# VectorE instead of ScalarE for the f16 high halves of the last 24 units of each attention

**Trace summary.** The page is one execution under the profiler, slowest core; times in us unless marked ns, Lnnn a source line. Parts: engine busy times, 40 slices in busy tenths (PEclk is TensorE's granted clock), DMA queues, the critical chain, the costliest instruction groups (busy, mean ns, idle before and its releaser), DMA issues. The chain is left out here.

```text
span 2516.2 us, 49528 instructions
## 1 busy us (share of the span) xinstructions
PE 2268.0 (90%) x18732; PEld 1822.3 (72%) x18732; DVE 1752.5 (70%) x3397; ACT 1419.6 (56%) x2467; POOL 996.6 (40%) x963
## 2 busy tenths in 40 slices
PE   6979999999999986989999999999964888988886
PEld 3548888888888864568888888888752655655554
DVE  6865767777686767846686776777643777777775
ACT  3444666666666663445666666666643555554553
POOL 1121445444454451112454454544442344344432
PEclk8989999999999987989999999999986999999998
DMA  3000010010010022000010011001023222333410
GB/s 106 26 26 10 2 35 18 18 35 18 19 35 18 25 69 75 26 17 10 1 35 18 18 35 34 19 18 35 18 76 84 78 66 74 97 95 92 103 33 22
DMA packets 85468, 103.22 MB, mean 41 GB/s; under 512 B 28429, under 2 KB 63510, under 8 KB 85228
## 3 DMA queue, kind: packets, MB, share of 16 engines
q1 hardware_dynamic: 71708, 69.65, 9.6%
q0 software_dynamic: 13376, 30.34, 4.4%
q10 hardware_dynamic: 144, 0.02, 0.0%
HBM read 59.14 MB, written 45.21 MB: 41 GB/s over the span
## 5 line engine op out<-in xcount | busy, mean ns | idle before, releaser
L686 PE MATMUL ps<-arena 128*128 128x256 f16 (+4 forms) x3136 | 895.1, 285 | 68.7 <-DVE arena L1896 36.1
L687 PE MATMUL ps<-arena 128*128 128x256 f16 (+4 forms) x3136 | 894.6, 285 | 0.0
L688 PE MATMUL ps<-arena 128*128 128x256 f16 (+4 forms) x3136 | 894.4, 285 | 0.0
L994 POOL TENSOR_TENSOR arena<-arena 128x512 f16<-128x512 f32 x512 | 558.0, 1093 | 694.0 <-ACT arena L1037 685.9
L1026 ACT ACTIVATE arena<-ps 128x512 f32<-128x512 f32 x512 | 305.5, 597 | 505.1 <-PE ps L688 500.4
L1223 PE MATMUL ps<-arena 128*128 128x257 f16 x2048 | 563.2, 275 | 11.1 <-ACTq L716 11.1
L1225 PE MATMUL ps<-arena 128*128 128x257 f16 x2048 | 560.1, 273 | 0.0
L1224 PE MATMUL ps<-arena 128*128 128x256 f16 x2048 | 559.7, 273 | 0.0
L1088 DVE TENSOR_TENSOR arena<-ps,arena 128x512 f32<-128x512 f32 x480 | 330.4, 688 | 287.5 <-ACT arena L1026 285.7
L686 PEld LDWEIGHTS ps<-arena 128*128 128x128 f16 (+1 forms) x3136 | 308.1, 98 | 172.7 <-issue 58.6
L1031 ACT ACTIVATE arena<-arena,score 128x512 f32<-128x512 f32 x512 | 365.3, 714 | 3.5 <-DVE arena L1076 3.2
(11 more groups left out here) (264 smaller groups left out, 2588.8 us busy)
## 6 DMA issues: line engine op xcount, KB each, us to landing
token_rows<-arena SPq DMA_DIRECT2D x16, 1026.0 KB
arena<-in_L_ffn_w SPq DMA_DIRECT2D x16, 1024.0 KB, 12.8
arena<-in_xT SPq DMA_DIRECT2D x16, 512.0 KB, 4.4
residual_rows<-arena SPq DMA_DIRECT2D x16, 512.0 KB, 2.9
arena<-residual_rows SPq DMA_DIRECT2D x16, 512.0 KB, 4.4
out_tokens<-arena SPq DMA_DIRECT2D x16, 512.0 KB
arena<-token_rows,arena POOLq DMA_INDIRECT x88, 3.9
out_tokens<-arena POOLq DMA_INDIRECT x88, 2.6
```

The lines of the kernel that those rows point to most:

```text
L686: nc.tensor.matmul(out, x_hi, y_hi, start=start and i == 0, stop=False)
L687: nc.tensor.matmul(out, x_hi, y_lo, start=False, stop=False)
L688: last = nc.tensor.matmul(out, x_lo, y_hi, start=False, stop=stop and i == len(parts) - 1)
L994: pool.tensor_tensor(g.pl[:, v % RING], kept(g, v), g.ph[:, v % RING], ALU.subtract).then_inc(s.p_lo2, 1)
```

**Timings so far.**

- median of 3 runs: 2521.26 us (2517.06 to 2521.91)
- profiled execution: its time, its span: 2517.9 us, 2516.2 us
- busy share PE, DVE, ACT, POOL: 90%, 70%, 56%, 40%
- high half on ScalarE, L1037: 619 ns, 512 in all
- exponential on ScalarE, L1031: 714 ns, 512 in all
- subtraction of the shift on VectorE, L1076: 683 ns, 512 in all
- low half on GpSimd, L994: 1093 ns, 512 in all
- value product of a unit, L1223 to L1225: 12 matmuls, starting 0.11 us apart in the drain

**Computes.**

```python
h = tokenizer(x)                                  # (2, 4096, 256)
h = concat([cls_tok, h], axis=1)                  # 4097 tokens
a = layernorm(h)
Q, K, V = a @ Wq + bq, a @ Wk + bk, a @ Wv + bv
weights = softmax(Q @ K.T / sqrt(256), axis=-1)
h = h + weights @ V
h = h + experts(layernorm(h))                     # top 1 of 8, with capacity
```

**Modification.** For steps whose unit t - 26 is 232 or more, ScalarE no longer makes the high half. VectorE makes it with the same waits, at the same step of its own program, between the subtraction of unit t - 22 and the epilogue work of the step. That is 24 units in each of the two batches, at steps 258 to 281. `tok_conv` keeps its place between steps 278 and 279.

```diff
+LATE = TOTAL - LEAD + 5
@@ att_scalar
-    if 0 <= t - LEAD + 3 < TOTAL:
+    if 0 <= t - LEAD + 3 < LATE:
         high(t - LEAD + 3)
@@ att_vector
+    def high(v):
+
+        dve.wait_ge(s.raised, z.V + v + 1)
+        dve.wait_ge(s.p_hi2, z.V + v)
+        dve.wait_ge(s.pv, z.V + v - RING + 1)
+        nc.vector.tensor_copy(g.ph[:, v % RING], kept(g, v)).then_inc(s.p_hi2, 1)
@@
     if 0 <= t - LEAD + 7 < TOTAL:
         subtract(t - LEAD + 7)
+    if LATE <= t - LEAD + 3 < TOTAL:
+        high(t - LEAD + 3)
```

**Effect.** New time over old: 1.0062, so slower.

The changed kernel took 2535.47 us, the median of five runs (2531.4 to 2538.69); the kernel before took 2521.17 us (2517.06 to 2521.91). The ratio is 1.0062, 95% interval 1.005 to 1.0073: 14.3 us slower. The profiled execution spans 2533.7 us against 2516.2, that is 17.5 us more, because the profiled run of before was among its fastest. One line was added ahead of most of the program and nine more ahead of the value products, so L410 of before is L411 now, L422 is L423, L453 is L454, L714 is L715, L994 is L995, L1031 is L1032, L1076 is L1077 and L1225 is L1235; the new high half is L1096.

The account below looks back on a forecast made before the run. The prediction held that ScalarE does not bound the drains, its high halves waiting for TensorE, and that VectorE's order adds time. 7.5 + 2.5 = 10 us, less 1.5 us slack, gave 2530 us, 8 times in 10 between 2522 and 2538 us.

Parts of the forecast that it names:

- ScalarE does not bound the drains: In both images' drains, ScalarE's high halves wait for TensorE, so taking 0.62 us a unit off ScalarE buys next to nothing.
- The last three high halves stand behind the taps: First image's drain: units 253 to 255 wait behind VectorE's 12 taps, moving the last product and tokenizer by about 7.5 us.
- The later routing result delays the store: Three high halves before the routing result delay the store and TensorE's awaited evacuation: 1 to 1.5 us each batch, some 2.5 us.
- Slack in the tokenizer: Tokenizer after the drain: its slack absorbs part of the delay, so 1.5 us is taken off the sum.
- The strongest way to the other side: Tokenizer work and slack swallow the late values, and freed ScalarE brings copies and convolution inputs forward: about 2515 us.

**Why the prediction was right in direction and range, and its sum too small.**

The main cause of the measured 14.3 us: in the drain of the first image, VectorE runs the twelve convolution taps of the second image (9.7 us) ahead of the high halves of the last three units. TensorE's next work in its program, the value products of these units, needs them, so it ran dry for 6.8 us and then worked about 20 of the last 36 matmuls of the drain at half clock. With only these three high halves moved to VectorE the kernel was already 10.9 us slower (ratio 1.0043, 1.0027 to 1.0058); with the taps placed behind them and all 24 still on VectorE it was 3.3 us slower (ratio 1.0014, 1.0003 to 1.0024).

**ScalarE does not bound the drains, so freeing it buys next to nothing: right for the time, with a small gain that was not foreseen.** ScalarE lost 26 us of busy time, and at the end of the first drain it now sat idle for 14.6 us waiting for the last value product, where it had waited 1.6 us. But TensorE's one wait for VectorE between the evacuations of blocks 13 and 14 (a product that spreads the shift of the last block over the partitions) fell from 5.0 and 5.4 us in the two images to 3.7 us in both, and was 3.7 to 4.0 us in every trace and image with 21 or all 24 units moved and 5.0 to 5.4 us in every one with none or only the last three. VectorE makes its input in a chain of small operations, and some of these ran faster; why they did was not tested.

**The last three high halves stand behind the taps and delay the last product, and all tokenizer work behind it, by 7.5 us: right mechanism, the term mis-sized.** It had the taps end near 946 us, then one high half, three low halves of 1.1 us each and a product of 1.3 us, with the last product at 951 us. The taps ended at 950.9 us and the last evacuation began at 958.9 us, 15.2 us later than before, of which 13.7 us arose behind the evacuation of block 14. With these three units alone moved, the time between the last two evacuations of the first image grew from 31.4 to 41.4 us, 10.0 us. Two parts of the sum were off:
- The start of the taps. They were to start a microsecond earlier than before, at about 935.4 us, and started at 941.2 us. The input that ScalarE evacuates for them (`tok_start`) came 4.3 us later than before, and the high half of one more unit, which waited for TensorE until 940.8 us, stood ahead of them. The taps themselves were shorter, 9.7 us for 11.0. In all their end was 4.9 us later than forecast.
- The way from the taps to the last product: 7.9 us for 5.0. VectorE's copy and GpSimd's low half take turns, so the low halves started 1.45 us apart (951.61, 953.05, 954.51 us) and not 1.1. And TensorE's clock was low: it had been idle for 6.8 us, the granted clock behind that was 0.50 (1.2 GHz), and the last 36 matmuls took 5.98 us, not 3.96. The third low half ended at 955.6 us and a product at full clock takes 1.3 us, so by estimate 1.8 us of the delay is the clock's, as the last product was over at 958.7 us and not at 956.9. The Trainium skill has this in "TensorE: Matmul & The Clock Gate", Part 1, "What's actually happening": the array falls back to 1.2 GHz when it has been idle, and activity releases it; the trace agrees, with matmuls 0.215 us apart behind the gap and 0.11 us apart from 957 us on.

**The later routing result delays the store and costs 1 to 1.5 us in each image: not shown.** The routing result ended at 905.0 us, 0.6 us later than before, and ScalarE waited 7.3 us for the store in place of 5.0. The time between the evacuations of blocks 13 and 14 was 41.5 us before and 42.6 us after in the first image, which looks like the term. But on a chip where the kernel before takes 10 us longer it was 43.3 and 43.0 us in two kernels that are unchanged up to there and 42.9 us in one with the change. In the second image it became shorter, 43.0 to 41.4 us, and on that chip it was 44.4 us without the change and 42.9 and 42.5 us with it.

**What the sum had at nothing: the drain itself runs slower with the high half on VectorE.** In the first image the traces account for 4.8 us of it, between the evacuation of block 14 and TensorE's first value product behind its `tok_upper` (20.6 us before, 25.4 us after). TensorE waited 1.2 us for low halves and 0.3 us for a layer norm of VectorE, where it had waited for neither, and 2.1 us in place of 0.6 ahead of `tok_upper`: 3.1 us more. That last wait goes back to VectorE, which with its copies came to clear the padded edges at 928.2 us and not at 923.7. Then `tok_upper` itself took 6.95 us in place of 5.25, at a granted clock of 0.75 instead of 1.00: 1.7 us. These 4.8 us are what stays when the taps are put behind the last three high halves (36.1 us between the last two evacuations, for 31.4 before), and the other 8.9 us are the gap and the slow products behind it. In the second image, where no taps stand in the way, the last two evacuations were 27.8 to 28.2 us apart in the four kernels with the copy of all or nearly all 24 units on VectorE and 25.3 and 24.8 us in the two without it there. In the changed kernel 2.3 of these 2.9 us are waits of TensorE for low halves (2.0 us) and for the layer norm (0.3 us). With the 1.6 us won between blocks 13 and 14, the second image's drain costs 1.3 us net. With only the second image changed the time was 2.5 us above (ratio 1.001, 0.9997 to 1.0023), which agrees but is not clear of zero. How much of the waits comes from the turns with GpSimd, and how much from VectorE's own longer program, was not separated: with the copy replaced by the maximum of the tile with itself the turns became longer (1.72 us a unit) and the kernel about 25 us slower.

**Slack in the tokenizer takes 1.5 us off: wrong.** From the last evacuation to the first tokenizer rows it took 8.6 us before and after; the whole 15.2 us went through. The rest of the tokenizer took 132 to 136 us in all kernels, 135.4 us in one whose first drain was as before.

In sum: forecast were 7.5 us for the last product of the first image, 2.5 us for the store and 1.5 us off, 8.5 us in all against 14.3 measured. The first of these terms was too small by about half, the other two were not there. The forecast of 2530 us was 5.5 us short; that the measured time still lay in the range of 2522 to 2538 us is owed to the width of the range and not to the sum. The strongest way to the other side, a tokenizer that swallows the late values, did not come about at all.

**What to carry to other kernels.**

An operation moved to an idle engine takes its place in that engine's program, and what stands ahead of it there counts as its latency; look for the one long batch of other work in the moved range before looking at busy shares. Here the last 3 of each image's 24 moved instructions made three quarters of the loss, all of it in the first image, and moving the batch behind them won 11 us back. And where the moved operation feeds one on GpSimd with both in SBUF, reckon with the sum of the two durations per step, not with the longer one: here 1.45 us for 0.42 and 1.09.

**What the runs showed of the hardware.**

- The copy of 128x512 f32 to f16 on VectorE took 0.42 us alone, less than ScalarE's 0.62 us, and 0.94 us when a low half of GpSimd was running. The Trainium skill says in "SBUF — State Buffer", "Who interferes with whom", that copies and casts on VectorE can lock the port pair shared with GpSimd for the whole instruction, so that the later one blocks; the trace agrees, at 1.45 us for the pair against 0.42 + 1.09 = 1.51 us of durations.
- The TENSOR_TENSOR with both inputs in SBUF took 0.68 us alone and 1.20 us beside a low half, while the subtraction with one input in PSUM stayed at 0.68 us. The same section says that an instruction of VectorE with two SBUF inputs contends with one of GpSimd that reads SBUF; the run agrees.
- The twelve taps (SCALAR_TENSOR_TENSOR, both tensors in SBUF) took 8.87 us with no low half of GpSimd beside them, 9.70 us with one, 11.04 us with three and 11.87 us with four. A low half beside them took 1.53 us instead of 1.09, and three in a row 4.19 us.
- In the second image's tokenizer, GpSimd once stood between two of its own small instructions (L468 and L470 of before) for 5.1 to 9.7 us without a wait that the profile shows, in all kernels. The time from the first to the last tokenizer rows went with it for the most part: 132.1 and 132.4 us where it was 5.4 and 5.1 us, 133.6 to 135.9 us where it was 8.2 to 9.7 us. Its cause was not looked for.
